# Second experts of a two-layer token model: first products in pairs on row halves, and each tile's eight outputs summed from one bank

## The diff under test

The weights of the first products are stored in pairs of experts: the even one on partitions 0 to 63, the odd one on 64 to 127. The rows of x are normalised twice side by side, so that one turn puts them on both halves; gamma, beta and the router's weights are loaded twice. The two first products of a pair stand on the two row halves and go to two banks; the router's four products are also spread over the halves. The second products now go by tile: one bank holds the eight outputs of a tile (8 x 64), opened by a bfloat16 product of three rows of ones with the biases split in three parts, on which the eight products accumulate. VectorE multiplies the whole bank with the shares into `parts`, beside a copy of the incoming rows which ScalarE puts there, and one reduction over nine entries gives the result. TensorE now works on the first products of chunk c+1 while it does the second products of chunk c. The split of the biases is made by VectorE at the start of the first experts' stage.

The lines taken out are those of the kernel above; of the added ones the core is:

```diff
+             (S.w1_1[0:D, :, :], A["w1_1"].rearrange("(q a) d h -> a d q h", a=2)[0]),
+             (S.w1_1[D:128, :, :], A["w1_1"].rearrange("(q a) d h -> a d q h", a=2)[1]), (S.w2_1[:, :, :], A["w2_1"].rearrange("e h d -> h e d")),
...
+             (S.b1_1[:, :], A["b1_1"].rearrange("e h -> h e")), (S.b2_row[:, :], A["b2_1"].rearrange("e d -> (e d)").partition_broadcast(3))]
...
+            def split_b2(eng):
+                split.start(eng)
+                do = split.do
+                do(V.tensor_copy(b2_part[:, 0, :], S.b2_row[:, :]))
+                do(V.tensor_tensor(b2_rest[:, 0, :], S.b2_row[:, :], b2_part[:, 0, :], ALU.subtract))
+                do(V.tensor_copy(b2_part[:, 1, :], b2_rest[:, 0, :]))
+                do(V.tensor_tensor(b2_rest[:, 1, :], b2_rest[:, 0, :], b2_part[:, 1, :], ALU.subtract))
+                do(V.tensor_copy(b2_part[:, 2, :], b2_rest[:, 1, :]))
+                do(V.tensor_scalar(b2_rest[:, 0, :], b2_part[:, 0, :], S.ident[0:3, 0:1], None, ALU.mult))
+                for k in (1, 2):
+                    do(V.scalar_tensor_tensor(b2_rest[:, 0, :], b2_part[:, k, :], S.ident[0:3, k:k + 1], b2_rest[:, 0, :],
+                                              ALU.mult, ALU.add))
+                do(V.tensor_copy(S.b2_3[:, :], b2_rest[:, 0, :]))
...
             def normed(c, r, reused):
                 if reused:
                     dve.wait_ge(turned, c - 1)
+                for k in range(CH):
+                    t = c * CH + k
+                    last = V.tensor_scalar(xr[:, r, k, :, :], bc(S.h[:, t, :].unsqueeze(1), [128, 2, D]), S.mean[:, t:t + 1],
+                                           r2[:, t:t + 1], ALU.subtract, ALU.mult)
+                last.then_inc(x_made, 1)
...
+            def multiply(c, r, k):
+                dve.wait_ge(y_ready, c * CH + k + 1)
+                V.tensor_tensor(parts[:, r, k, 0:E1, :], y_bank(k).rearrange("p (e d) -> p e d", d=D),
+                                bc(share[:, r, k, :].unsqueeze(2), [128, E1, D]), ALU.mult).then_inc(weighed, 1)
+
+            def total(c, r, k):
+                if k == 0:
+                    dve.wait_ge(h_put, c + 1)
+                    if c >= 2:
+                        dve.wait_ge(sent[r], 16 * (c // 2))
+                dve.wait_ge(weighed, c * CH + k + 1)
+                V.reduce_sum(acc[:, r, k, :], parts[:, r, k, :, :].rearrange("p e d -> p d e"), AX.X).then_inc(summed, 1)
+
+            def chunk(c, r, after, second):
+                multiply(c, r, 0)
+                if after:
+                    logit(c + 1)
+                    dve.wait_ge(logits_read, 2 * (c + 2))
+                    best()
+                total(c, r, 0)
+                if second:
+                    normed(c + 2, r, True)
+                multiply(c, r, 1)
+                if after:
+                    st.wait()
+                    where()
+                total(c, r, 1)
+                if after:
+                    st.wait()
+                    mark_best()
+                    st.wait()
+                    mark_hot()
+                multiply(c, r, 2)
+                if after:
+                    st.wait()
+                    spread()
+                    gate(c + 1)
+                total(c, r, 2)
+                if after:
+                    st.wait()
+                    weigh()
+                multiply(c, r, 3)
+                if after:
+                    st.wait()
+                    shares(1 - r)
+                total(c, r, 3)
...
             def turn_x(c, r):
+                pe.wait_ge(x_made, c + 1)
+                if c > 0:
+                    pe.wait_ge(x_copied, c)
+                    pe.wait_ge(logits_read, 2 * c)
                 for k in range(CH):
+                    last = nc.tensor.transpose(x_bank[:, T * k:T * k + T], xr[:, r, k, :, :].rearrange("p a d -> p (a d)"),
+                                               S.ident[:, :])
                 last.then_inc(turned, 1)
 
+            def router(c, r):
                 pe.wait_ge(x_copied, c + 1)
+                if c > 0:
+                    pe.wait_ge(logits_read, 2 * c)
+                for k in range(0, CH, 2):
+                    for a in range(2):
+                        rows = slice(D * a, D * a + D)
+                        last = M(score_bank[a][:, E1 * (k // 2):E1 * (k // 2) + E1], xT[rows, r, T * (k + a):T * (k + a) + T],
+                                 S.wr1[rows, :], start=True, stop=True)
                 last.then_inc(scored, 1)
 
+            def up(c, r, p):
+                pe.wait_ge(x_copied, c + 1)
+                if c * NP2 + p >= 2:
+                    pe.wait_ge(gelued, 2 * (c * NP2 + p - 1))
+                for a in range(2):
+                    rows = slice(D * a, D * a + D)
+                    last = M(up_bank(p, a)[:, :], S.w1_1[rows, p, :], xT[rows, r, :], start=True, stop=True)
+                last.then_inc(hidden, 1)
+
+            def down(c, r, k):
+                pe.wait_ge(gelued, (c + 1) * E1)
+                if c * CH + k >= 2:
+                    pe.wait_ge(weighed, c * CH + k - 1)
+                M(y_bank(k)[:, :], S.ones_bf[0:3, :], S.b2_3[:, :], start=True, stop=False)
+                for e in range(E1):
+                    last = M(y_bank(k)[:, D * e:D * e + D], hid[:, r, e, T * k:T * k + T], S.w2_1[:, e, :],
+                             start=False, stop=(e == E1 - 1))
                 last.then_inc(y_ready, 1)
 
             turn_x(0, 0)
+            for p in range(NP2):
+                up(0, 0, p)
+            router(0, 0)
+            turn_x(1, 1)
+            for c in range(NCH):
+                r = c % 2
+                after = c + 1 < NCH
+                for half in range(2):
+                    if after:
+                        up(c + 1, 1 - r, 2 * half)
+                        up(c + 1, 1 - r, 2 * half + 1)
+                    if after and half == 0:
+                        router(c + 1, 1 - r)
+                    down(c, r, 2 * half)
+                    down(c, r, 2 * half + 1)
+                    if c + 2 < NCH and half == 0:
+                        turn_x(c + 2, r)
...
+            def put_h(c, r):
+                if c >= 2:
+                    act.wait_ge(summed, (c - 1) * CH)
+                N(parts[:, r, :, E1, :], S.h[:, c * CH:(c + 1) * CH, :], ACT.Copy).then_inc(h_put, 1)
+
+            def tanh(c):
+                act.wait_ge(differed, c + 1)
+                N(gap[:, :], gap[:, :], ACT.Tanh, scale=0.5).then_inc(tanhed, 1)
+
+            def gelus(c, r, p):
+                act.wait_ge(hidden, c * NP2 + p + 1)
+                if c >= 2 and p == 0:
+                    act.wait_ge(y_ready, (c - 1) * CH)
+                for a in range(2):
+                    e = 2 * p + a
+                    N(hid[:, r, e, :], up_bank(p, a)[:, :], ACT.Gelu, bias=S.b1_1[:, e:e + 1]).then_inc(gelued, 1)
...
+            gelus(0, 0, 0)
+            gelus(0, 0, 1)
+            copy_x(1, 1)
+            gelus(0, 0, 2)
+            tanh(0)
+            gelus(0, 0, 3)
+            put_h(0, 0)
+            for c in range(NCH):
+                r = c % 2
+                after = c + 1 < NCH
+                if after:
+                    gelus(c + 1, 1 - r, 0)
+                    put_h(c + 1, 1 - r)
+                    gelus(c + 1, 1 - r, 1)
+                    tanh(c + 1)
+                    if c + 2 < NCH:
+                        copy_x(c + 2, r)
+                    gelus(c + 1, 1 - r, 2)
+                    gelus(c + 1, 1 - r, 3)
```

More of the change, by code:

```diff
@@ L143, in _ @@
             st.done(V.memset(S.qkT[D:128, :, :, :], 0.0))
-            st.done(V.memset(S.w1_1[D:128, :, :], 0.0))
             st.done(V.memset(S.ones_bf[:, :], 1.0))
@@ L290, in weights_to_load @@
              (L.wo[:, :, :], A["wo"].rearrange("o (h e) -> o h e", e=D)),
-             (S.gamma[:, :], col(A["gamma"])), (S.beta[:, :], col(A["beta"])), (S.wr1[:, :], A["wr1"]),
+             (S.gamma[0:D, :], col(A["gamma"])), (S.gamma[D:128, :], col(A["gamma"])), (S.beta[0:D, :], col(A["beta"])),
+             (S.beta[D:128, :], col(A["beta"])), (S.wr1[0:D, :], A["wr1"]), (S.wr1[D:128, :], A["wr1"]),
              (S.br1[:, :], A["br1"].partition_broadcast(128)),
-             (S.w1_1[0:D, :, :], A["w1_1"].rearrange("e d h -> d e h")), (S.w2_1[:, :, :], A["w2_1"].rearrange("e h d -> h e d")),
-             (S.b1_1[:, :], A["b1_1"].rearrange("e h -> h e")), (S.b2_1[:, :], A["b2_1"])]
+             (S.w1_1[0:D, :, :], A["w1_1"].rearrange("(q a) d h -> a d q h", a=2)[0]),
+             (S.w1_1[D:128, :, :], A["w1_1"].rearrange("(q a) d h -> a d q h", a=2)[1]), (S.w2_1[:, :, :], A["w2_1"].rearrange("e h d -> h e d")),
+             (S.b1_1[:, :], A["b1_1"].rearrange("e h -> h e")), (S.b2_row[:, :], A["b2_1"].rearrange("e d -> (e d)").partition_broadcast(3))]
     return L, pairs
@@ L1387, in experts_stage @@
         ys = sb("ys", [128, 2, CH, D])
+        b2_part = sb("b2_part", [3, 3, E1 * D], BF16)
```

(201 more changed lines are left out.)

## The program it belongs to

```python
def _L1_ffn_ref(x, gamma, beta, Wr, br, W1, b1, W2, b2):
    # E = 8 experts, K = 2 chosen, D = 64 in, H = 128 hidden, 64 out
    mu = jnp.mean(x, axis=-1, keepdims=True)
    var = jnp.mean(jnp.square(x - mu), axis=-1, keepdims=True)
    xn = (x - mu) * jax.lax.rsqrt(var + EPS) * gamma + beta
    logits = jnp.einsum('bsd,de->bse', xn, Wr) + br
    top_vals, top_idx = jax.lax.top_k(logits, K)
    w = jax.nn.softmax(top_vals, axis=-1)
    w_full = jnp.einsum('bsk,bske->bse', w, jax.nn.one_hot(top_idx, E, dtype=w.dtype))
    y = jnp.zeros(x.shape[:-1] + (DOUT,), x.dtype)
    for e in range(E):
        h = jax.nn.gelu(jnp.einsum('bsd,dh->bsh', xn, W1[e]) + b1[e], approximate=False)
        y_e = jnp.einsum('bsh,hd->bsd', h, W2[e]) + b2[e]
        y = y + y_e * w_full[..., e, None]
    return y
...
h = h + _L0_ffn_ref(_layernorm(h, axis=-1), ...)    # 64 experts, two per token: experts_stage
h = h + _L1_attn_ref(_layernorm(h, axis=-1), ...)   # grouped_stage
h = h + _L1_ffn_ref(_layernorm(h, axis=-1), ...)    # second_experts_stage
```

## Baseline

| | before |
|---|---|
| median of three runs | 900.48 us (899.66 to 901.25) |
| the profiled execution, its own time | 901.61 us |
| span of its profile | 899.7 us |
| TensorE busy, products | 585.2 us (65%) |
| TensorE busy, weight loads | 415.3 us (46%) |
| VectorE busy | 504.3 us (56%) |
| ScalarE busy | 241.8 us (27%) |
| mean granted TensorE clock | 0.803 |

### Profiler output for the unedited kernel

The page is one execution under the profiler, slowest core; times in us unless marked ns, Lnnn a source line. Parts: engine busy times, 40 slices in busy tenths (PEclk is TensorE's granted clock), DMA queues, the critical chain, the costliest instruction groups (busy, mean ns, idle before and its releaser), DMA issues. The chain is left out here.

```text
span 899.7 us, 12241 instructions
## 1 busy us (share of the span) xinstructions
PE 585.2 (65%) x4059; PEld 415.3 (46%) x4060; DVE 504.3 (56%) x1713; ACT 241.8 (27%) x402; POOL 264.0 (29%) x371
## 2 busy tenths in 40 slices
PE   0796899400089656255019993466778776999998
PEld 0465365300077544044009993223444344777776
DVE  5795223399826779852014552355777753666564
ACT  0221122570011111011003441233444433443433
POOL 1120100386533200277733444356451000000000
PEclk9999999755568855555558997668998985999999
DMA  3260000000000081000014551001000000000000
GB/s 147 40 213 1 0 1 1 0 0 0 0 1 1 1 164 26 8 25 26 26 34 94 116 117 42 12 16 21 16 17 5 1 1 1 7 7 8 12 7 12
DMA packets 57413, 27.61 MB, mean 31 GB/s; under 512 B 47591, under 2 KB 54471, under 8 KB 56583
## 3 DMA queue, kind: packets, MB, share of 16 engines
q1 hardware_dynamic: 36360, 18.45, 8.2%
q10 hardware_dynamic: 16896, 4.20, 2.1%
q0 software_dynamic: 4096, 4.20, 1.8%
HBM read 15.29 MB, written 11.54 MB: 30 GB/s over the span
## 5 line engine op out<-in xcount | busy, mean ns | idle before, releaser
L2003 DVE SCALAR_TENSOR_TENSOR acc<-banks,share,acc 128x64 f32<-128x64 f32 x256 | 55.0, 278 | 46.9 <-PE banks L2087 44.5
L2087 PEld LDWEIGHTS banks<-w,hid 128*128 128x128 f32 x512 | 65.4, 192 | 23.4 <-issue 22.8
L1303 POOL DMA_INDIRECT slot_x<-xn,slot_u x64 | 63.8, 997 | 41.1 <-DVE before L1253 21.9
L1709 POOL DMA_INDIRECT yg<-slot_y,slot_u x64 | 62.9, 982 | 30.0 <-issue 18.2
L2078 PE MATMUL banks<-x4T,w 128*128 128x512 f32 x128 | 69.7, 640 | 0.0
L2139 ACT ACTIVATE hid<-banks,b 128x512 f32<-128x512 f32 x64 | 43.8, 686 | 72.7 <-PE banks L2078 72.7
L2087 PE MATMUL banks<-w,hid 128*128 128x64 f32 x512 | 63.1, 269 | 0.0
L1029 PE MATMUL banks<-ident,qk_rows 128*128 128x128 f32 x64 | 10.9, 327 | 76.5 <-POOL qk_rows L1001 76.5
L1750 PE MATMUL banks<-x3T,qkT 128*128 128x512 f32 x80 | 51.7, 742 | 11.0 <-ACT yk L1858 8.1
L1427 PE MATMUL banks<-ident,xs 128*64 128x128 f32 x128 | 18.3, 291 | 48.2 <-DVE xsT L1512 48.2
L1525 POOL COPY w1e<-w 65x128 f32 x128 | 31.2, 289 | 53.2 <-PE banks L1436 39.9
(11 more groups left out here) (374 smaller groups left out, 1388.2 us busy)
## 6 DMA issues: line engine op xcount, KB each, us to landing
slot_x<-zeros SPq DMA_DIRECT2D x4, 1024.0 KB, 7.6
xs<-slot_x SPq DMA_DIRECT2D x32, 128.0 KB, 2.3
slot_y<-ys ACTq DMA_DIRECT2D x32, 128.0 KB, 2.0
x_bc<-in_x SPq DMA_DIRECT2D x1, 2048.0 KB
w<-in_w SPq DMA_DIRECT2D x1, 2048.0 KB
idx_bc<-idx_scratch SPq DMA_DIRECT2D x1, 1024.0 KB, 4.2
slot_x<-xn,slot_u POOLq DMA_INDIRECT x64, 2.1
yg<-slot_y,slot_u POOLq DMA_INDIRECT x64, 2.4
```

The costliest lines, as they stand in the source:

```text
L1303: nc.gpsimd.indirect_dma_start(A["slot_x"], bass.IndirectOffsetOnAxis(ap=S.slot_u[:, c, b:b + 1], axis=0), S.xn[:, b, :], None).then_inc(s ...
L1709: nc.gpsimd.indirect_dma_start(yg[:, j, b, :], None, A["slot_y"], bass.IndirectOffsetOnAxis(ap=S.slot_u[:, j, b:b + 1], axis=0)).then_inc( ...
L2003: add_st.done(V.scalar_tensor_tensor(acc[:, r, k, :], S.ps[4 + e % 4][:, D * k:D * k + D], share[:, r, k, e:e + 1], acc[:, r, k, :], ALU.m ...
L2087: last = M(S.ps[4 + e % 4][:, D * k:D * k + D], hid[:, e % 4, T * k:T * k + T], S.w2_1[:, e, :], start=True, stop=True)
```

## A guess before measuring

TensorE was taken to set the last stage's pace, busy 17.00 of 17.00 us a chunk. Chunks of about 14 us save 25 over eight, shorter ends about 2, the bias split costs about 1: 874 us, between 865 and 887.

## On the chip

New time over old: 1.0052, so slower.

| | before | with the change |
|---|---|---|
| median of seven runs | 899.75 us (898.84 to 901.25) | 904.36 us (902.98 to 908.92) |
| ratio, 95% interval | | 1.0052 [1.0036, 1.0068] |
| span of the profiled execution | 899.7 us | 904.0 us |
| last stage, first turn of x to the end | 147.26 us | 150.62 us |
| granted TensorE clock in that stretch, mean | 0.96 | 0.76 |

The kernel is slower by half a per cent, where 26 us less were forecast.

A forecast was written before the change was run, and what follows sets the result against it.

The forecast's parts named there:

- The split of the biases: Start of the first experts: splitting the biases into three parts, nine short VectorE operations, costs about 1 us.
- TensorE's work: Last stage: falls to about 12.8 us a chunk, with first products at 3.7 instead of 7.4 us.
- the forecast of 14: Last stage: a chunk takes about 14 us, waiting included, 3.1 less than before, 25 over eight chunks.
- The row halves: Last stage: two first products on separate row halves overlap at the price of one, 7.4 to 3.7 us a chunk.
- The prediction's strongest way to a slower kernel: Row halves run one after the other in fp32: 3.7 us a chunk return, kernel about 904 us; chance of slower 0.06.
- The wait: Last stage: after two tiles TensorE waits 1 to 1.5 us for normalised rows VectorE makes for the chunk after next.
- The ends: Shorter ends, beside the eight chunks of the last stage, were to give about 2 us more.

## Afterwards

### Why the prediction was wrong

**The main cause: TensorE's clock.** The prediction took its durations from a chunk that ran at a granted clock of 1.00 and assumed, without saying so, that the reordered stage would run at it too. This is the step that failed. With the change the granted clock of the last stage (753.38 us to the end) is 0.76 on average against 0.96 before. At two levels, 0.5 and 1.0, that is about 72 us at 1.2 GHz ((1 - 0.76) / 0.5 of 150.62 us) against 12 us ((1 - 0.96) / 0.5 of 147.26 us). Work takes 1.8 to 1.9 times as long there (two pairs 3.46 us against 1.92, a tile's second products 3.60 against 1.93), so by estimate the sixty more microseconds cost about 27 of the 30 us by which the forecast of 874 us was missed. A chunk tells the same: it takes 17.06 us, of which 13.6 are TensorE's work at the full clock and, since TensorE is busy for 16.99 of it, the other 3.4 nearly all the clock's, where the forecast of 14 had 12.8 of work and 1.2 of waiting. Two runs show it as the cause. With the rows of x normalised ahead of each chunk and one pair of first products ahead of each tile, the kernel lost its clock in the profiled execution for about 41 us behind a gap of 2.1 us in which the first chunk's pipeline fills, and took 899.22 us (ratio 0.9952 [0.9906, 0.9998] to the kernel before); three useless wide products in that gap held the clock until the last chunk, and it took 882.01 (0.9799 [0.9773, 0.9826]), 6.6 us of it still lost to the clock in the last chunk. And the change with 16 useless wide products between its tiles, with its order and its wait kept, took 892.73 us (0.9923 [0.9895, 0.9951]) where the change takes 904.36 (1.0052 [1.0036, 1.0068]).

**Why the clock fell: open in part.** The change works by tile: two tiles of second products (64 columns each) run behind each other with no wide first product (512 columns) between, about 4.5 us at the full clock, and the last chunk is second products alone. In the trace of the change the clock goes to half in the second of such tiles (823.2 us), with TensorE busy without a gap, and comes back with the two pairs of first products behind. But such a run alone isn't enough. Of a chunk's two runs of two tiles only the first lowers the clock; in the other (813.28 to 817.78) it stays full. And the kernel before has a run of its own: at the end of each chunk the second products of three experts, the turn of the shares and the biases take 4.04 us without a wide product. Its pieces in the chain of waits (L2087 the second products, L2066 the turn, L2072 the biases), and TensorE in that window (busy us, clock, DMA):

```profile
809.26 0.84 PE banks L2087 x8
810.10 0.44 PE banks L2066 x4
810.54 1.73 PE banks L2087 x16
812.27 1.03 PE banks L2072 x8
```

```profile
809.26:813.30 4.04, 4.04 (x38) 1.00 0.00 0
```

The rival, that the wait for the normalised rows lowers it, doesn't hold as the trigger: with the rows made early and no wait the clock still fell in three runs of two tiles and in the last chunk, and with a wide product between the tiles it stayed full from 784 us on although a wait of 0.33 us was left. Removing the wait did help, to 890.37 us, and from 798 to 872 us the clock then held through the same runs of two tiles. Nor do pairs on 64 rows lower it wherever they stand: one pair ahead of each tile, met at the full clock, kept it for about 80 us. What decides whether such a run lowers the clock is left open. What the runs show is a remedy: with a wide product ahead of each second tile the clock held in the last chunk too, where it fell in the five other kernels that sum by tile. Whether the place of the product did it, or only more wide work, was not tried apart. The Trainium skill ("TensorE: Matmul & The Clock Gate", What's actually happening) says that half rate is the default and that a monitor of how busy the engine has been lifts it. The trace agrees with the two levels; that page's account of falls in loops (HAM oscillation) is of idle gaps, and here the engine's records show none at the fall.

**The row halves: right.** The prediction took two first products on separate halves at the price of one. Pairs take 0.96 us, 0.48 a product, against 0.93 before. The prediction's strongest way to a slower kernel, about 904 us because the halves run one after the other, met the time by accident: its mechanism didn't occur. The Trainium skill ("TensorEngine Tiling (Array Packing)", Theoretical Speedup) gives up to a factor of 2 where a dimension is 64 or less; the trace agrees, with 0.93 to 0.48.

**TensorE's work: mis-sized by 0.8 us a chunk.** The prediction's sum was 12.8 us; with the rows early, a chunk at the full clock and without a wait takes 13.6. The eight second products of a tile take 1.93 us, 7.7 a chunk, where 6.7 was carried over from the order by expert (why they take longer was not tried); the four opening products take 0.32 each, 1.28, where 1.0 was guessed; against that the router fell from 0.99 to 0.34 us, which wasn't counted on.

**The wait: the right place and size, but it never showed.** A wait of 1 to 1.5 us a chunk was forecast where TensorE turns the rows that VectorE has to normalise first. From the end of a first tile VectorE needs 3.46 us until the rows are ready (805.24 to 808.70), and the second tile takes 2.25 at the full clock: 1.2 us. At half the clock that tile takes 3.15 us and its opening product 0.32, so the wait was covered by the loss. Within the 3.46 us the sum of nine entries has 1.03; alone it takes 1.13 us, where the prediction's price, 0.824 us for 640 elements, gives 0.74. It reads its entries 64 elements apart, and the rows used as a price read neighbours; that this is the reason was not tried.

**The ends: wrong sign.** Shorter ends were to give 2 us. The last stage less eight chunks is 10.2 us before (147.26 less 8 x 17.13) and 14.1 with the change (150.62 less 8 x 17.06). The last chunk's four tiles took 14.3 us (885.33 to 899.66) where four times 2.25 are 9.0: the clock took 5.3.

**The split of the biases: no cost seen.** 1 us was forecast. From the start of the first experts' stage (its first memset) to the first turn of x in the last stage it is 287.91 us before and 286.67 with the change; the six traces of kernels with the split have 286.6 to 288.8, so 1 us can't be told from their spread.

### What to carry to other kernels

A sum of durations holds only at the clock at which they were measured. When a change splits wide products from narrow ones, ask what TensorE is left with between two wide ones, and read the granted clock beside the busy time: a TensorE that is busy in every slice can still be at half speed. Here wide products between runs of narrow ones helped. Look also at the gaps where a pipeline fills: one of 2.1 us was followed by 41 us at half the clock.

### What the hardware showed that was not expected

- With the change the clock fell to half with TensorE busy 1.00 of 1.00 us on both sides of the fall, in second products of 64 columns (at 823.2 us). The kernel before ran 4.04 us of such narrow work in a chunk at a clock of 1.00.
- At half the clock an even mix of pairs and tiles didn't bring it back for about 41 us of unbroken work; the same mix, met at the full clock, kept it for about 80 us. Two pairs in a row brought it back in every chunk of the change; with the wide products added, the first two pairs (764.81 to 768.36 us) didn't, and the next two (780.13 to 783.85) did.
- Useless work made the kernel faster: 16 products of 0.91 us added to the change took the median from 904.36 to 892.73 us, and three in the filling gap took the reordered kernel from 899.22 to 882.01.
